# Splitting a quantiser's subtraction over VectorE and GpSimd, and moving a router's sums to GpSimd

**Profile.** One profiled execution on the slowest core, in us unless ns is written; L12 is line 12 of the kernel. 1 busy time (PEld: TensorE's weight loads), 2 busy tenths in 40 slices (PEclk: granted clock), 3 DMA queues, 4 the chain that ended last, 5 costly groups with the idle time before them and its releaser, 6 DMA issues. The chain is left out here.

```text
span 1042.9 us, 22149 instructions
## 1 busy us (share of the span) xinstructions
PE 899.7 (86%) x8501; PEld 459.0 (44%) x8501; DVE 808.4 (78%) x1607; ACT 612.4 (59%) x1280; POOL 201.2 (19%) x231
## 2 busy tenths in 40 slices
PE   5389999999999898984689999999988998776788
PEld 3212222222222223873345455555435666645568
DVE  7799999999999851656787888777852587799687
ACT  3218888888888786443246677676653346333552
POOL 2102033331302110540200001003000023144121
PEclk9659999999999998996679999999978998988699
DMA  3721535434326321111645644333201000000001
GB/s 82 197 69 57 121 78 139 90 79 92 97 78 146 110 47 17 51 33 49 190 104 147 159 103 102 83 85 84 46 7 31 4 2 1 1 0 1 3 6 36
DMA packets 62677, 73.71 MB, mean 71 GB/s; under 512 B 21143, under 2 KB 46864, under 8 KB 62558
## 3 DMA queue, kind: packets, MB, share of 16 engines
q1 hardware_dynamic: 50718, 51.59, 20.3%
q0 software_dynamic: 8576, 17.86, 7.0%
q10 hardware_dynamic: 3280, 2.86, 0.9%
HBM read 44.59 MB, written 18.16 MB: 60 GB/s over the span
## 5 line engine op out<-in xcount | busy, mean ns | idle before, releaser
L1009 DVE TENSOR_REDUCE a_negmax<-a_mbank 128x1 f32<-128x1024 f32 (+4 forms) x640 | 488.2, 818 | 70.1 <-PE a_mbank L813 34.6
L966 ACT ACTIVATE a_probs<-a_ebank 128x512 f32<-128x512 f32 (+3 forms) x896 | 435.8, 554 | 165.0 <-PE a_ebank L843 89.2
L834 PE MATMUL a_ebank<-b_moving,b_still 50*128 50x512 bf16 (+4 forms) x1280 | 269.2, 367 | 19.6 <-ACT a_probs L966 12.3
L805 PE MATMUL a_mbank<-a_moving,a_still 48*128 48x512 bf16 (+4 forms) x1280 | 262.4, 376 | 27.1 <-DVE a_negmax L973 14.3
L857 PE MATMUL a_acc<-a_probs,a_slot_v 128*32 128x512 f32 (+3 forms) x1792 | 224.4, 573 | 1.1 <-ACT a_probs L966 1.1
L834 PEld LDWEIGHTS a_ebank<-b_moving,b_still 58*64 58x64 bf16 (+1 forms) x1280 | 85.4, 102 | 253.6 <-ACT a_probs L966 199.0
L805 PEld LDWEIGHTS a_mbank<-a_moving,a_still 56*64 56x64 bf16 (+1 forms) x1280 | 69.1, 104 | 93.6 <-DVE a_negmax L1009 65.5
L843 PE MATMUL a_ebank<-a_bias_b,anti 64*64 64x176 bf16 (+4 forms) x1728 | 88.6, 232 | 0.0
L843 PEld LDWEIGHTS a_ebank<-a_bias_b,anti 64*64 64x64 bf16 x1728 | 70.0, 111 | 9.8 <-issue 1.5
L813 PE MATMUL a_mbank<-bias_a,anti 64*64 64x176 bf16 (+3 forms) x576 | 65.2, 238 | 0.0
L857 PEld LDWEIGHTS a_acc<-a_probs,a_slot_v 128*32 128x32 f32 x1792 | 35.5, 108 | 50.9 <-issue 40.7
(11 more groups left out here) (384 smaller groups left out, 1123.0 us busy)
## 6 DMA issues: line engine op xcount, KB each, us to landing
a_slot_v<-vo SPq DMA_DIRECT2D x16, 512.0 KB
b_moving<-stack SPq DMA_DIRECT2D x64, 96.0 KB
b_still<-stack SPq DMA_DIRECT2D x32, 192.0 KB
a_still<-stack SPq DMA_DIRECT2D x60, 96.0 KB, 2.7
a_moving<-stack SPq DMA_DIRECT2D x60, 96.0 KB, 2.8
expert<-in_expert_rows POOLq DMA_DIRECT2D x8, 578.0 KB, 4.0
a_bias_b<-trow SPq DMA_DIRECT2D x32, 66.0 KB
b_moving<-a_mparts SPq DMA_DIRECT2D x124, 2.0 KB
```

What stands on the lines that cost most here:

```text
L805: last = nc.tensor.matmul(mbank[COLS * c:COLS * (c + 1), bank, lo - left:hi - left], S.a_still[rows, q % 2, pr, at[c]:at[c] + COLS], S.a_m ...
L834: last = nc.tensor.matmul(ebank[COLS * c:COLS * (c + 1), s % NE, lo:512], S.b_still[rows, buf, pr, at:at + COLS], S.b_moving[rows, buf, h, ...
L966: nc.scalar.activation(probs[:, g % 2, j, lows[g]:512], ebank[:, s % NE, lows[g]:512], ACT.Exp).then_inc(p_full, 1)
L1009: nc.vector.tensor_reduce(to[:, at:at + 1], mbank[:, (index - 1) % NM, 0:right - left], AX.X, ALU.max, negate=True).then_inc(m_empty, 2 if ...
```

**Old kernel.**

- median of 3 runs: 1040.82 us (1040.66 to 1045.6)
- profiled execution: 1044.67 us, span 1042.9 us
- TensorE matmul busy: 899.7 us (86%)
- VectorE busy: 808.4 us (78%)
- ScalarE busy: 612.4 us (59%)
- GpSimd busy: 201.2 us (19%)
- mean granted TensorE clock: 0.918

**Reference program.**

```python
# layer 0: top-1 of 8 experts
probs = softmax(xn @ w_gate + b_gate); weight, expert = max(probs), argmax(probs)
# layer 2: FP4 quantise and dequantise in blocks of 16 channels
def fp4_quant_dequant(x):
    xb = x.reshape(..., -1, 16)
    scale = maximum(max(abs(xb)) / 6.0, 1e-12)
    idx = searchsorted(MID, abs(xb / scale))
    return (GRID[idx] * sign(xb) * scale).reshape(x.shape)
gate, y = fp4_linear(x, w_gate), fp4_linear(x, w_up)      # 128 -> 352
return fp4_linear(silu(gate) * y, w_down)                 # 352 -> 128
```

**Change tried.** In the quantised loop GpSimd subtracts the magic number only for the first tile of a group (352 columns); VectorE does so for the second tile, after its addition and before it hands the group over. In the front phase of layer 0 VectorE ends with the scaling of the expert counts and a copy of the ranks to SBUF; the sums behind them are done on GpSimd at the start of the attention phase (slots), but for the expert of each block, which VectorE computes behind the last row maxima of that phase. The arrays between live in columns 768 and up of xnT. The twelve stores of the other rows of the stack, which SyncE issued in the front phase, are issued by ScalarE at the start of the attention phase; in layer 1 they were there already, behind two semaphore increments, and now come before these.

```diff
@@ front_phase, route(), VectorE
+                dve.wait_ge(v_done, CHUNKS)
+                nc.vector.tensor_tensor(pick, tie[:], spread(mx[:, 2, :]), ALU.is_equal).then_inc(picked, 1)
...
                 dve.wait_ge(ranked, 1)
-                own.step(nc.vector.tensor_scalar(count[:], gp[:, 0:E], 1.0 / P, (P / 2 - 0.5) / P, ALU.mult, ALU.add))
-                own.step(nc.vector.tensor_scalar(count[:], count[:], MAGIC, None, ALU.add))
-                own.step(nc.vector.tensor_scalar(blocks[:], count[:], MAGIC, None, ALU.subtract))
-                own.step(nc.vector.tensor_copy(end[:, 0:1], blocks[:, 0:1]))
-                for e in range(1, E):
-                    own.step(nc.vector.tensor_tensor(end[:, e:e + 1], end[:, e - 1:e], blocks[:, e:e + 1], ALU.add))
...
-                nc.vector.tensor_copy(S.expert_at[:], which[:]).then_inc(routed, 1)
+                nc.vector.tensor_scalar(router(S)["count"], gp[:, 0:E], 1.0 / P, (P / 2 - 0.5) / P, ALU.mult, ALU.add
+                                        ).then_inc(routed, 1)
+                nc.vector.tensor_copy(router(S)["rank"], tp[:, 1, 0:P].rearrange("p (t e) -> p t e", e=E)).then_inc(routed, 1)
                 dve.wait_ge(routed, 4)
@@ front_phase, SyncE
-                for k in range(CHUNKS // BATCH):
-                    for side in range(2):
-                        for dma in store_split(sp, S, k, side, OTHERS):
-                            dma.then_inc(S.stored[k], 16)
@@ attention_phase, GpSimd
+            def slots():
+                order.step(nc.gpsimd.tensor_scalar(count, count, MAGIC, None, ALU.add))
+                order.step(nc.gpsimd.tensor_scalar(blocks, count, MAGIC, None, ALU.subtract))
+                order.step(nc.gpsimd.tensor_copy(end, blocks))
+                for e in range(1, E):
+                    order.step(nc.gpsimd.tensor_tensor(end[:, e:e + 1], end[:, e - 1:e], blocks[:, e:e + 1], ALU.add))
+                nc.gpsimd.tensor_tensor(first, end, blocks, ALU.subtract).then_inc(ends_ready, 1)
...
+                order.step(nc.gpsimd.tensor_copy(S.slot[:], R["slot"]))
@@ attention_phase, ScalarE
             nc.scalar.preload_act_table(ACT.Exp)
+            for k in range(CHUNKS // BATCH):
+                for side in range(2):
+                    for dma in store_split(act, S, k, side, OTHERS):
+                        dma.then_inc(S.stored[k], 16)
@@ attention_phase, VectorE, behind the last split of maxima
+                dve.wait_ge(ends_ready, 1)
+                order.step(nc.vector.tensor_tensor(R["past"], numbers.unsqueeze(2).to_broadcast([P, NB, E]),
+                                                   R["end"].unsqueeze(1).to_broadcast([P, NB, E]), ALU.is_ge))
+                order.step(nc.vector.tensor_reduce(R["which"], R["past"], AX.X, ALU.add))
+                order.step(nc.vector.tensor_scalar(R["which"], R["which"], float(E - 1), None, ALU.min))
+                order.step(nc.vector.tensor_copy(S.expert_at[:], R["which"]))
@@ second_phase, GpSimd
-                u = turns[g % 2]["u"][:]
-                nc.gpsimd.tensor_tensor(u, u, turns[g % 2]["magic"][:], ALU.subtract).then_inc(rounded, 1)
+                u, magic = (turns[g % 2][n][:, 0:F] for n in ("u", "magic"))
+                nc.gpsimd.tensor_tensor(u, u, magic, ALU.subtract).then_inc(rounded, 1)
@@ second_phase, VectorE
-                fp4_steps(nc, own, h[:, g % 2, :], None, G * F // FP4, turns[g % 2]).then_inc(lifted, 1)
+                own.step(fp4_steps(nc, own, h[:, g % 2, :], None, G * F // FP4, turns[g % 2]))
+                u, magic = (turns[g % 2][n][:, F:G * F] for n in ("u", "magic"))
+                V.tensor_tensor(u, u, magic, ALU.subtract).then_inc(lifted, 1)
```

More of the change, by code:

```diff
@@ L127, in front_phase @@
             ones_row = sb("ones_row", [2, SEQ], BF16)
-            logit, expo, tie, pick, within = (sb(n, [P, NT, E]) for n in ("logit", "expo", "tie", "pick", "within"))
+            logit, expo, tie = (sb(n, [P, NT, E]) for n in ("logit", "expo", "tie"))
+            pick = router(S)["pick"]
             mx = sb("mx", [P, 5, NT])
             total = sb("total", [P, P])
[L131 to L135, removed]
+            picks = pick.rearrange("p t e -> p (t e)")
         block = ctx.enter_context(nc.Block())
@@ L290, in route @@
                 numbers = S.ranks[:, base:base + NT]
-                which_block = S.ranks[:, base + NT:base + NT + NB]
                 falling = S.ranks[:, base + NT + NB:base + NT + NB + E]
@@ L303, in route @@
                 own.step(nc.vector.tensor_reduce(mx[:, 2, :], tie[:], AX.X, ALU.max))
-                nc.vector.tensor_tensor(pick[:], tie[:], spread(mx[:, 2, :]), ALU.is_equal).then_inc(picked, 1)
+                dve.wait_ge(v_done, CHUNKS)
+                nc.vector.tensor_tensor(pick, tie[:], spread(mx[:, 2, :]), ALU.is_equal).then_inc(picked, 1)
                 own.step(nc.vector.tensor_reduce(mx[:, 3, :], expo[:], AX.X, ALU.add))
@@ L384, in _, with router @@
             if first:
-                for k in range(CHUNKS // BATCH):
-                    for side in range(2):
-                        for dma in store_split(sp, S, k, side, OTHERS):
-                            dma.then_inc(S.stored[k], 16)
                 sp.wait_ge(ones_loaded, 32)
+def router(S):
+    at = 6 * P
+    place = {}
+    for n, cols in (("pick", NT * EXPERTS), ("rank", NT * EXPERTS), ("count", EXPERTS), ("blocks", EXPERTS), ("end", EXPERTS),
+                    ("first", EXPERTS), ("slot", NT), ("past", NB * EXPERTS), ("which", NB)):
+        place[n] = S.xnT[:, at:at + cols]
+        at += cols
+    assert at <= TOK
+    for n in ("pick", "rank", "past"):
+        place[n] = place[n].rearrange("p (t e) -> p t e", e=EXPERTS)
+    return place
 def store_split(eng, S, k, side, rows):
@@ L544, in attention_phase @@
         if sort:
+            E = EXPERTS
+            R = router(S)
+            ends_ready = sem("ends_ready")
             W = P + NEAR
+            assert 2 * W <= 6 * P
             spare = S.xn[:].rearrange("p t c -> p (t c)")
@@ L690, in load_expert @@
                 pool.dma_start(S.expert[:, e, :], S.expert_rows[e * P:(e + 1) * P]).then_inc(expert_loaded, 16)
+            def slots():
+                order = Order(nc, ctx, pool, f"{name}_slots")
+                over_t = lambda a: a.unsqueeze(1).to_broadcast([P, NT, E])
+                count, blocks, end, first, rank = (R[n] for n in ("count", "blocks", "end", "first", "rank"))
+                order.step(nc.gpsimd.tensor_scalar(count, count, MAGIC, None, ALU.add))
[4 more added lines that the diff above has]
+                nc.gpsimd.tensor_tensor(first, end, blocks, ALU.subtract).then_inc(ends_ready, 1)
+                pool.wait_ge(ends_ready, 1)
+                order.step(nc.gpsimd.tensor_scalar(first, first, float(P), None, ALU.mult))
+                order.step(nc.gpsimd.tensor_tensor(rank, rank, over_t(first), ALU.add))
+                order.step(nc.gpsimd.tensor_tensor(rank, rank, R["pick"], ALU.mult))
+                order.step(nc.gpsimd.tensor_tensor(rank[:, :, 0:4], rank[:, :, 0:4], rank[:, :, 4:8], ALU.add))
+                order.step(nc.gpsimd.tensor_tensor(rank[:, :, 0:2], rank[:, :, 0:2], rank[:, :, 2:4], ALU.add))
+                order.step(nc.gpsimd.tensor_tensor(R["slot"], rank[:, :, 0], rank[:, :, 1], ALU.add))
+                order.step(nc.gpsimd.tensor_copy(S.slot[:], R["slot"]))
             def load_sorted(first, end):
@@ L727, in _ @@
                 pool.dma_start(rel[0:BUCKETS, :], S.bias_table).then_inc(table_loaded, 16)
+                slots()
                 third = len(loads) // 3
@@ L943, in _ @@
                 act.sem_inc(acc_empty, 1)
[L944 to L947, removed]
             act.wait_ge(m_empty, NM + (TURN + 1))
@@ L1020, in _ @@
             if sort:
+                order = Order(nc, ctx, dve, f"{name}_experts")
+                numbers = S.ranks[:, 3 * P + E + NT:3 * P + E + NT + NB]
+                dve.wait_ge(ends_ready, 1)
[4 more added lines that the diff above has]
+                order.step(nc.vector.tensor_copy(S.expert_at[:], R["which"]))
                 dve.wait_ge(acc_empty, 1)
```

**Forecast.** VectorE was taken to bound both places, the front stage's end and the quantised loop, without idle time. 1040.8 us less 4.4 at the front stage and 1.6 in the loop gave 1034.8 us, range 1031.5 to 1038.5.

**Effect.** The kernel needs nearly the same time, 0.47% less.

Over 20 runs each the changed kernel took 1036.28 us in the median and the kernel before 1041.4 us; the ratio is 0.9953 with a 95% interval of 0.9934 to 0.9972, so 4.9 us less (2.9 to 6.9). The single profiled executions have spans of 1042.9 and 1041.8 us. That is 1.1 us apart: a single execution of either kernel varies by more than the change moves (before 1035.74 to 1047.3 us, after 1033.54 to 1044.97 us), so the stages have to be compared one by one.

The account below looks back on a forecast made before the run.

Parts of the forecast that it names:

- The front stage's end gives 4.4 us: End of the first front stage: relieved of VectorE's chain of small dependent operations, it ends near 37.8 us, 4.4 us saved.
- This counts only with the stores moved away: First front stage: the 4.4 us count only because SyncE's twelve stack stores, issued until 39.44 us, move to ScalarE.
- The loop gives 1.6 us although VectorE gets more work: Quantised loop: VectorE gets 0.56 us more per group, but seven gaps and the tail shorten by 0.2 us each.
- the end of the hold: Quantised loop: VectorE's scale operation waits for GpSimd's product; from VectorE's addition to there, 3.29 us becomes 3.09 us.
- The other side: Loop and attention's opening: the loop pays 3.7 us and late stores give 4.4 us back, near 1044.5 us; slower 0.03.
- the scale operation slow by itself: Quantised loop: the scale operation's 1.07 us are its own, no wait for GpSimd, so the loop pays 3.7 us.
- the late stores costing the opening back: Attention's opening: it waits for the late stores and gives the 4.4 us back.
- The chances: Whole kernel: 0.60 faster by over 0.5%, 0.37 within 0.5%, 0.03 slower.

**Why the prediction was right, and where its numbers stood.**

The forecast was 1034.8 us (1031.5 to 1038.5), 6.0 us below before. Measured: 4.9 us below (2.9 to 6.9), and 6.9 us below in a second measurement (ratio 0.9934, 0.9907 to 0.9960). The front stage's end, the loop and its last product give 5.9 us together in the traces, between the two: 4.4 us at the front stage's end, which is the main cause, and 1.5 us in the loop.

- *The front stage's end gives 4.4 us.* Right, and the main cause of the outcome. The first attention opened 6.12 us behind TensorE's last routing product before and 1.72 us after, 4.40 us less. With the router and store parts of the change alone the opening was at 1.71 us and the time 4.1 us below before (ratio 0.9961, 0.9932 to 0.9990). VectorE's chain of small dependent operations, each of 0.15 to 0.35 us, was what the stage's end waited for; the sums themselves were needed by nobody until far into attention (the slots are first read at 211.68 us, with attention open at 39.75).
- *This counts only with the stores moved away.* Right. With the twelve stores put back on SyncE in the front stage attention opened 3.66 us behind the product instead of 1.72, and 3.10 in a second profile, since the stage then ended with their issue. Beside the changed kernel on one chip that version's median was 1037.36 us against 1035.31, with intervals that overlap. In the kernel before SyncE's issue ended 2.8 us ahead of VectorE's chain (39.44 against 42.21 us), which hid it.
- *The loop gives 1.6 us although VectorE gets more work.* Right in the mechanism, and 1.5 us as the loop and its last product show it. VectorE's scale operation (44 columns per partition, two inputs in SBUF) is held until GpSimd's product is finished. Before, it took 1066 ns in the median and 203 ns where no GpSimd operation ran; after, 320; with the whole subtraction on VectorE, so that GpSimd was done 0.74 us ahead, 205. From the end of the addition to the end of the hold it was 3.29 us before and 3.09 after (956.87 to 959.96), as forecast to the last digit. The eight additions took 48.6 us from first to last before and 47.3 after; from the last addition's start to the end of GpSimd's last product it was 4.11 us (962.24 to 966.35) and then 3.92 (962.74 to 966.66). The split alone gave a ratio of 0.9968 (0.9944 to 0.9991), or 3.3 us.

  The forecast ended its count with that product, and behind it more came out than it had: from the last addition's start to the end of the span it is 79.1 us in all five profiles with the half split, and 80.6 and 80.2 us in the two where GpSimd subtracts all 704 columns. That is 1.1 to 1.5 us, of which the product's earlier end is 0.2. TensorE's clock returned to its upper level 17.8 to 18.4 us behind the last addition in the five and 20.4 and 19.5 us behind it in the two. With the whole subtraction on VectorE it was 80.8 us, with the clock low once more from 40.8 to 47.6 us behind the addition, so the clock alone can move this stretch by as much. No run shows whether the split brings these 0.9 to 1.3 us about or whether the clock happened to fall so, and they may be luck.

  The Trainium skill, on the page "SBUF — State Buffer", section "SBUF: two separate sides", says that VectorE and GpSimd share a pair of ports as an exclusive lock, that a VectorE operation with two SBUF inputs takes part in it against a GpSimd operation that reads SBUF, and that the loser waits for the whole instruction. By that rule the hold ends with GpSimd's product, whatever the size of the held operation, and the trace agrees: ends at 959.89 and 959.96 us. It agrees too that a reduction with one input isn't held (958.73 to 959.60, 0.87 us, under the same product).
- *The other side* (the scale operation slow by itself, the late stores costing the opening back, 1044.5 us) is refuted in both halves: the first by the 205 ns with GpSimd's product out of the way and by the shorter loop, the second by the first exponent, which begins 31.67 or 31.68 us behind the opening in all eight profiles, with the late stores and without. A small cost later in attention can't be told from the scatter: from the opening to the loop's first addition it is 868.5 us in the mean of the four profiles with late stores and 869.2 in that of the four without.
- *The chances.* "Faster by over 0.5%" had 0.60; the first measurement's centre, 0.47%, lies just on the other side of that line, with an interval across it. What was left out of the account is the spread of executions.

The spans of the two single profiles differ by only 1.1 us, because the middle of the program took longer in the second. The changed kernel's first profile opened attention 3.8 us earlier and yet began layer 2's loop 1.8 us later than before's. Most of these 5.6 us lie where the granted clock was lower: from the second attention's opening to layer 2 the stretch took 362.7 us at a mean of 0.91 and 358.4 us at 0.93 before. The first attention took 2.7 us more. There the clock was at its lower level (1.2 GHz) from the routing until 81.5 us before and 79.4 us after, 38.0 and 39.7 us from the opening. The windows of the kernel before:

```profile
77.00:81.00 4.00, 4.00 (x20) 0.87 (x18) 2.50 (x3) 2.12 (x5) 0.00 (x0) 0.50 0.00 0
81.00:83.00 2.00, 2.00 (x17) 0.48 (x14) 1.86 (x2) 1.68 (x4) 0.00 (x0) 0.88 0.00 0
```

And of the changed kernel:

```profile
77.00:79.00 2.00, 2.00 (x11) 0.45 (x10) 1.61 (x2) 1.68 (x4) 0.00 (x0) 0.50 0.00 0
79.00:81.00 2.00, 1.96 (x16) 0.40 (x8) 1.36 (x2) 1.29 (x3) 0.00 (x0) 0.90 0.00 0
```

From there on VectorE's conversions of row maxima to bf16 follow each other after 20.15 and 20.71 us alternately in all eight profiles for most of the attention, whichever parts of the change they have. The main exceptions are the eleventh interval, of 21.0 to 23.0 us, and one near 340 us. In the latter TensorE waits for the stored maxima, 1.7 us in the kernel before:

```profile
PE a_ebank L834 <- DMA b_moving<-a_mparts: 1.7, 1, 1.7
```

The interval took 22.77 us there and 24.05 in the changed kernel, both with a fall of the clock behind it, and 20.14 with the loop's split alone, without either. The wait, of 1.2 to 1.8 us, is there with the change and without it: in all four profiles with the late stores and in two of the four without them, too few to tell whether the stores have a part in it.

**What to carry to other kernels.**

Before the last engine of a stage is relieved, look at when each of the others ends, its DMA issuing included, since the second to end is the new bound; then ask which of the results are needed at once, and move the rest behind the boundary to an engine that idles there. Work shared between VectorE and GpSimd isn't priced by busy time: a VectorE operation much longer than its like, which ends with GpSimd's, was a hold here, and extra work on VectorE that lets GpSimd finish sooner can pay, up to the point where the hold is gone. Below half a per cent, compare the gaps of the touched stretches against a common event in each trace, and let the times only confirm them.

**What the runs showed of the hardware that was not expected.**

- Eight profiles of nearly the same program spanned 1032.7 to 1043.7 us, and went with the mean granted clock: 0.932 at the shortest, 0.912 at the longest. VectorE's loop, which does not depend on that clock, took 47.3 to 47.4 us in every version with the half split and 48.6 to 48.7 us in the three kernels without it. The Trainium skill, on the page "TensorE: Matmul & The Clock Gate", Part 1, calls the number of slow matmuls at a kernel's start run-variable for the same kernel. No profile here has a low clock at the kernel's start; the low stretch that begins with the routing varied in the like way, and ended 36.7 to 39.7 us after attention opened, at 39.7 and 38.9 us in two profiles of the changed kernel.
- Where the clock was full and no DMA was late, an attention interval repeated to 0.01 to 0.02 us across kernels and chips.
- ScalarE needed 10.9 to 11.5 us in four profiles to issue the twelve stores for which SyncE needed 8.2 to 8.5 in the four others. ScalarE's table load (1.28 us) began with the first of them at 39.58 us; no run shows whether it is part of the difference.
